# B's spread onto diagonals, whole or in quarters, in a selective scan with two FFNs and a windowed attention

### What does this kernel compute?

```python
x_dbl = jnp.einsum('bld,ed->ble', x, x_proj_w)
delta_r = x_dbl[..., :DT_RANK]                    # DT_RANK = 128
B = x_dbl[..., DT_RANK:DT_RANK + D_STATE]         # D_STATE = 16
C = x_dbl[..., DT_RANK + D_STATE:]
delta = softplus(jnp.einsum('blr,dr->bld', delta_r, dt_proj_w) + dt_proj_b)
A = -jnp.exp(A_log)
dA = jnp.exp(delta[..., None] * A[None, None])
dBu = (delta * u)[..., None] * B[:, :, None, :]   # u = x
def step(h, inp):
    dA_t, dBu_t, C_t = inp
    h = dA_t * h + dBu_t
    y_t = jnp.einsum('bdn,bn->bd', h, C_t)
    return (h, y_t)
...
x = layernorm(x + y + u * D)
x = layernorm(x + ffn_ternary(x))
x = layernorm(x + attention(x))
x = layernorm(x + ffn(x))
```

### Which lines change?

`b_diag` is laid out as four quarters, each with the four states of one `dBu.n`, and `b_tok` likewise. Each quarter is made by an operation of its own (128x512 in place of 128x2048) with its own semaphore, and `dBu.n` waits for quarter n alone. In VectorE's list the first sequence has quarter 0 where `b_diag` was and quarters 1 to 3 behind `state.3`; the second sequence has all four where `b_diag` was. A quarter of the second sequence waits for the matmuls of the first that read the same quarter. ScalarE's rounding of the ternary weights becomes a piece of its own (`round`), directly ahead of `ternary`, with the same two operations in the same place.

```diff
     "dve": """
-        0.P.relu 0.S.delta 0.P.b_diag 0.S.state.0 0.S.state.1 0.S.state.2 0.S.state.3 0.S.state.4 0.S.state.5
+        0.P.relu 0.S.delta 0.P.b_diag.0 0.S.state.0 0.S.state.1 0.S.state.2 0.S.state.3 0.P.b_diag.1
+        0.P.b_diag.2 0.P.b_diag.3 0.S.state.4 0.S.state.5 0.S.state.6 0.S.state.7 1.P.relu 0.S.state.8
...
-        0.S.scales.1 0.S.state.12 0.S.state.13 0.S.state.14 0.S.state.15 1.P.b_diag 0.S.prod.6 1.S.state.0
+        0.S.state.15 1.P.b_diag.0 1.P.b_diag.1 1.P.b_diag.2 1.P.b_diag.3 0.S.prod.6 1.S.state.0 1.S.state.1
...
-        b_diag = at_place("b_diag", [P, ROWS * NS, BLOCK], F32, at_weights2 + WEIGHT_BYTES)
+        b_diag = at_place("b_diag", [P, NS // QUAD, ROWS * QUAD, BLOCK], F32, at_weights2 + WEIGHT_BYTES)
...
-        b_tok = at_place("b_tok", [P, SEQS, ROWS, NS], F32, at_rd)
+        b_tok = at_place("b_tok", [P, SEQS, NS // QUAD, ROWS * QUAD], F32, at_rd)
...
-        bdg = sig("B_diagonals_made", 1)
+        bdg = [sig(f"B_diagonals_made_{q}", 1) for q in range(NS // QUAD)]
...
+            elif kind == "b_diag":
+
+                q = at[0]
+                btc.wait(eng, j, 1)
+                eng.wait_ge(s_block, 1)
+                if j:
+                    eng.wait_ge(s_made, q + 1)
+                eng.tensor_tensor(b_diag[:, q], b_tok[:, j, q].unsqueeze(2).broadcast_to([P, ROWS * QUAD, BLOCK]),
+                                  block_ident[:].unsqueeze(1).broadcast_to([P, ROWS * QUAD, BLOCK]), ALU.mult
+                                  ).then_inc(bdg[q].sem, 1)
...
-                elif kind == "b_diag":
-
-                    btc.wait(dve, j, 1)
-                    dve.wait_ge(s_block, 1)
-                    if j:
-                        dve.wait_ge(s_made, NS // QUAD)
-                    dve.tensor_tensor(b_diag[:], b_tok[:, j].rearrange("p a n -> p (a n)").unsqueeze(2)
-                                      .broadcast_to([P, ROWS * NS, BLOCK]),
-                                      block_ident[:].unsqueeze(1).broadcast_to([P, ROWS * NS, BLOCK]), ALU.mult
-                                      ).then_inc(bdg.sem, 1)
...
-                    bdg.wait(pe, j, 1)
+                    bdg[n].wait(pe, j, 1)
...
-                                                    b_diag[rows, a * NS + QUAD * n:a * NS + QUAD * (n + 1)],
+                                                    b_diag[rows, n, a * QUAD:(a + 1) * QUAD],
```

More of the change, by code:

```diff
@@ L74 @@
         0.S.dA.8 0.S.dA.9 0.S.dA.10 0.S.dA.11 0.S.sizes.1 0.S.dA.12 0.S.dA.13 0.S.dA.14 0.S.dA.15 0.S.sizes.2
[L75 to L88, removed]
@@ L89 @@
-        1.C.ffn.1.5 1.C.high.1 1.C.ffn.1.6 1.C.ffn.1.7 1.C.high.2 1.C.high.3
+        1.S.dA.0 1.P.b_turn 1.S.dA.1 1.S.dA.2 1.S.dA.3 1.P.du_turn 0.S.round.0 0.S.ternary.0 1.S.dA.4 1.S.dA.5
+        1.S.dA.6 1.S.dA.7 0.S.round.1 0.S.ternary.1 1.S.dA.8 0.A.turn.0 1.S.dA.9 1.S.dA.10 1.S.dA.11 0.A.ffn.0.0
+        1.S.dA.12 0.A.ffn.0.1 1.S.dA.13 1.S.dA.14 1.S.dA.15 0.A.high.0 0.A.ffn.0.2 0.A.ffn.0.3 0.S.round.2
+        0.S.ternary.2 0.A.ffn.0.4 0.A.ffn.0.5 0.A.high.1 0.A.ffn.0.6 0.A.ffn.0.7 0.A.high.2 0.A.high.3 0.S.qkv
@@ new lines @@
+        1.A.turn.0 1.S.high2.0 1.A.ffn.0.0 1.A.ffn.0.1 1.A.ffn.0.2 0.B.turn.1 1.A.ffn.0.3 1.A.ffn.0.4 1.A.high.0
+        1.A.ffn.0.5 0.B.k 1.A.high.1 0.B.q 1.A.ffn.0.6 1.A.ffn.0.7 1.A.high.2 0.B.score.0.0 0.B.score.0.1
+        0.B.score.0.2 0.B.score.0.3 0.B.score.1.0 0.B.score.1.1 0.B.score.1.2 0.B.score.1.3 0.B.score.2.0
+        0.B.ptrans.0.0 0.B.score.2.1 1.B.turn.1 0.B.ptrans.0.2 0.B.ptrans.1.0 0.B.ptrans.1.2 0.B.rd.0 1.B.k
+        0.B.score.2.2 0.B.score.2.3 1.B.q 0.B.ptrans.2.0 0.B.ptrans.2.2 0.B.ptrans.3.0 0.B.ptrans.3.2
@@ new lines @@
+        1.B.score.0.0 1.B.score.0.1 0.B.rd.1 1.B.score.0.2 1.B.score.0.3 1.B.score.1.0 1.B.score.1.1
+        1.B.score.1.2 1.B.score.1.3 1.B.ptrans.0.0 1.B.score.2.0 1.B.score.2.1 1.B.ptrans.0.2 1.B.ptrans.1.0
+        1.B.ptrans.1.2 0.C.turn.2 1.B.score.2.2 1.B.score.2.3 1.B.ptrans.2.0 1.B.ptrans.2.2 1.B.ptrans.3.0
+        1.B.ptrans.3.2 0.C.ffn.1.0 0.C.ffn.1.1 0.C.ffn.1.2 1.B.rd.0 1.B.rd.1 0.C.ffn.1.3 0.C.ffn.1.4 0.C.ffn.1.5
+        0.C.ffn.1.6 1.C.turn.2 0.C.ffn.1.7 1.C.ffn.1.0 1.C.ffn.1.1 1.C.ffn.1.2 1.C.ffn.1.3 1.C.ffn.1.4
@@ L90 @@
+        0.C.high.3 1.C.high.0 1.C.ffn.1.5 1.C.high.1 1.C.ffn.1.6 1.C.ffn.1.7 1.C.high.2 1.C.high.3
     """,
     "dve": """
-        0.P.relu 0.S.delta 0.P.b_diag 0.S.state.0 0.S.state.1 0.S.state.2 0.S.state.3 0.S.state.4 0.S.state.5
-        0.S.state.6 0.S.state.7 1.P.relu 0.S.state.8 0.S.state.9 0.S.state.10 0.S.state.11 0.S.scales.0
-        0.S.scales.1 0.S.state.12 0.S.state.13 0.S.state.14 0.S.state.15 1.P.b_diag 0.S.prod.6 1.S.state.0
-        1.S.state.1 1.S.state.2 1.S.state.3 0.A.norm.0 0.A.aggr.0 0.A.eps.0 1.S.state.4 1.S.state.5 0.A.apply.0
@@ L96 @@
[L96 to L115, removed]
@@ L116 @@
-        0.C.apply.3.1 1.C.apply.3.0 1.C.down.1.1 1.C.norm.3.1 1.C.aggr.3.1 1.C.eps.3.1 1.C.apply.3.1
+        0.P.relu 0.S.delta 0.P.b_diag.0 0.S.state.0 0.S.state.1 0.S.state.2 0.S.state.3 0.P.b_diag.1
+        0.P.b_diag.2 0.P.b_diag.3 0.S.state.4 0.S.state.5 0.S.state.6 0.S.state.7 1.P.relu 0.S.state.8
+        0.S.state.9 0.S.state.10 0.S.state.11 0.S.scales.0 0.S.scales.1 0.S.state.12 0.S.state.13 0.S.state.14
+        0.S.state.15 1.P.b_diag.0 1.P.b_diag.1 1.P.b_diag.2 1.P.b_diag.3 0.S.prod.6 1.S.state.0 1.S.state.1
@@ new lines @@
+        1.S.state.2 1.S.state.3 0.A.norm.0 0.A.aggr.0 0.A.eps.0 1.S.state.4 1.S.state.5 0.A.apply.0 1.S.state.6
+        1.S.state.7 0.S.scales.2 0.A.turn.0 1.S.state.8 1.S.state.9 1.S.state.10 1.S.state.11 0.A.ffn.0.0
+        0.A.ffn.0.1 0.A.gate.0.0 0.A.gate.0.1 1.S.state.12 1.S.state.13 1.S.state.14 1.S.state.15 0.A.ffn.0.2
+        0.A.ffn.0.3 0.A.gate.0.2 0.A.gate.0.3 0.A.ffn.0.4 0.A.ffn.0.5 0.A.gate.0.4 0.A.gate.0.5 0.A.ffn.0.6
+        0.A.ffn.0.7 0.A.gate.0.6 0.A.gate.0.7 1.A.norm.0 1.A.aggr.0 1.A.eps.0 1.A.apply.0 0.A.down.0.0
@@ new lines @@
+        1.A.turn.0 0.A.down.0.1 0.A.norm.1 0.A.aggr.1 1.A.ffn.0.0 0.A.eps.1 1.A.gate.0.0 1.A.ffn.0.1 0.A.apply.1
+        1.A.gate.0.1 1.A.ffn.0.2 1.A.gate.0.2 0.B.turn.1 1.A.ffn.0.3 1.A.ffn.0.4 1.A.gate.0.3 1.A.ffn.0.5
+        1.A.gate.0.4 1.A.gate.0.5 0.B.k 0.B.q 1.A.ffn.0.6 1.A.gate.0.6 1.A.ffn.0.7 0.B.score.0.0 0.B.score.0.1
+        0.B.score.0.2 1.A.gate.0.7 1.A.high.3 0.B.v 0.B.score.0.3 0.B.score.1.0 0.B.score.1.1 0.B.score.1.2
+        0.B.score.1.3 1.A.down.0.0 1.A.down.0.1 1.A.norm.1 1.A.aggr.1 1.A.eps.1 0.B.score.2.0 0.B.score.2.1
@@ new lines @@
+        1.A.apply.1 0.B.ptrans.0.1 0.B.ptrans.1.1 1.B.turn.1 0.B.score.2.2 0.B.score.2.3 1.S.low2.0 1.B.k
+        0.B.ptrans.2.1 1.B.q 0.B.ptrans.3.1 1.B.score.0.0 1.B.score.0.1 0.B.pv.0 1.S.high2.1 1.B.score.0.2
+        1.B.score.0.3 0.B.pv.1 1.B.v 1.B.score.1.0 1.B.score.1.1 1.B.score.1.2 1.B.score.1.3 0.B.out_proj
+        0.B.norm.2 0.B.aggr.2 0.B.eps.2 1.B.score.2.0 1.B.score.2.1 1.B.ptrans.0.1 0.B.apply.2 1.B.ptrans.1.1
+        1.B.score.2.2 1.B.score.2.3 0.C.turn.2 1.B.ptrans.2.1 1.B.ptrans.3.1 0.C.ffn.1.0 0.C.ffn.1.1 1.B.pv.0
@@ new lines @@
+        1.B.pv.1 0.C.ffn.1.2 0.C.ffn.1.3 1.B.out_proj 0.C.hidden.0 0.C.hidden.1 1.B.norm.2 0.C.ffn.1.4
+        1.B.aggr.2 0.C.high.0 1.B.eps.2 1.B.apply.2 0.C.high.1 0.C.ffn.1.5 0.C.ffn.1.6 1.C.turn.2 0.C.high.2
+        1.S.high2.2 1.S.low2.2 0.C.ffn.1.7 1.C.ffn.1.0 0.C.low.0 1.C.ffn.1.1 1.C.ffn.1.2 0.C.low.1 1.C.ffn.1.3
+        0.C.low.2 0.C.low.3 1.C.ffn.1.4 1.C.ffn.1.5 1.C.ffn.1.6 1.C.ffn.1.7 1.C.low.0 1.C.low.1 1.C.low.2
+        0.C.down.1.0 1.C.low.3 0.C.down.1.1 0.C.norm.3.0 0.C.aggr.3.0 0.C.norm.3.1 0.C.eps.3.0 0.C.aggr.3.1
@@ L117 @@
+        0.C.eps.3.1 1.C.down.1.0 1.C.norm.3.0 0.C.apply.3.0 1.C.aggr.3.0 1.C.eps.3.0 0.C.apply.3.1 1.C.apply.3.0
+        1.C.down.1.1 1.C.norm.3.1 1.C.aggr.3.1 1.C.eps.3.1 1.C.apply.3.1
     """,
@@ L154, with alone @@
 WARM_UP = 8
+def alone(which, *piece):
+    return piece in ORDERS[which]
 class Signal:
@@ L433, in await_bank @@
                 scn.wait(nc.tensor, SEQS - 1, NS)
-        def alone(which, *pieces_):
-            return all(p in ORDERS[which] for p in pieces_)
         def take(j, stage, *piece, part=0):
@@ L489, in shared @@
                 eng.wait_ge(c_in[g % SLOTS_C], 16 * (g // SLOTS_C + 1))
-                if (j or n) and not alone(which, ((g - 1) // NP, "S", kind, (g - 1) % NP)):
+                if (j or n) and not alone(which, (g - 1) // NP, "S", kind, (g - 1) % NP):
                     ch.wait(eng, j, n)
@@ L504, in shared @@
                                       ).then_inc(s_size[n], 1)
+            elif kind == "b_diag":
[7 more added lines that the diff above has]
+                                  ).then_inc(bdg[q].sem, 1)
+            elif kind == "round":
+                n = at[0]
+                eng.wait_ge(s_size[n], 1)
+                eng.wait_ge(s_scale, SCALE_STEPS * n + 2)
+                w, inv = w_raw[:, n], q_inv[:, n:n + 1]
+                if which == "act":
```

(11 more changed lines are left out.)

### What does the profiler show before the change?

One profiled execution on the slowest core, in us unless ns is written; L12 is line 12 of the kernel. 1 busy time (PEld: TensorE's weight loads), 2 busy tenths in 40 slices (PEclk: granted clock), 3 DMA queues, 4 the chain that ended last, 5 costly groups with the idle time before them and its releaser, 6 DMA issues.

```text
span 174.5 us, 3776 instructions; the slowest of 8 cores (172.4 to 174.5 us)
## 1 busy us (share of the span) xinstructions
PE 149.0 (85%) x1398; PEld 131.0 (75%) x1398; DVE 134.7 (77%) x261; ACT 121.6 (70%) x318; POOL 74.8 (43%) x60
## 2 busy tenths in 40 slices
PE   7975286767589998988999999999999996999990
PEld 2543276755389997978998888776989896999980
DVE  0266776989979999868789799898934478999953
ACT  2269998799995999737687998889976333376100
POOL 7100758690977689894235010036100012356131
PEclk9999576987957999999999999999999999999999
DMA  5879995232580000795000000000000000000011
GB/s 123 238 186 262 299 267 191 89 64 60 63 299 1 4 4 0 239 292 196 0 0 2 4 0 6 0 0 4 2 4 0 0 4 0 0 0 4 2 58 62
DMA packets 7810, 13.20 MB, mean 76 GB/s; under 512 B 688, under 2 KB 4464, under 8 KB 7792
## 3 DMA queue, kind: packets, MB, share of 16 engines
q1 hardware_dynamic: 7792, 12.96, 25.7%
HBM read 12.37 MB, written 0.59 MB: 74 GB/s over the span
## 4 chain that ended last, share of the span: by engine, by line
PE 66%; DVE 18%; issue 7%; ACT 6%; POOL 1%; POOLq 0%; DVEq 0%
PE ps L1028 29%; DVE hs L854 9%; PE ps L1142 7%; PE ps L1092 7%; PE ps L1197 6%; PE ps L1058 4%; DVE th L854 3%; ACT P L787 3%; PE ps L1222 2%; PE ps L1181 2%; PE ps L1004 2%; PE ps L1184 2%; PE ps L1109 2%; DVE b_diag L861 1%; PE ps L1052 1%
## 5 line engine op out<-in xcount | busy, mean ns | idle before, releaser
L854 DVE TENSOR_TENSOR_SCAN hs<-dA,ps 128x512 f32<-128x512 f32 x24 | 27.5, 1203 | 7.5 <-PE ps L1092 7.5
L716 ACT ACTIVATE dA<-delta,A_neg 128x255 f32<-128x255 f32 x64 | 27.7, 497 | 2.4 <-DVE hs L854 1.5
L492 POOL TENSOR_TENSOR hs<-hs,cs 128x1024 f32<-128x1024 f32 x9 | 21.2, 2368 | 17.2 <-DVE hs L854 17.1
L787 ACT ACTIVATE P<-ps,nb 128x128 f32<-128x128 f32 (+1 forms) x64 | 24.6, 467 | 2.6 <-DVE nb L964 2.6
L661 POOL TENSOR_TENSOR rstd<-var_eps,half_neg 128x2 f32<-128x2 f32 (+1 forms) x10 | 6.4, 644 | 38.0 <-DVE var_eps L886 37.9
L1092 PE MATMUL ps<-b_diag,du_tok 32*128 32x128 f32 x256 | 12.1, 339 | 10.9 <-DVE hs L854 6.9
L1092 PEld LDWEIGHTS ps<-b_diag,du_tok 32*128 32x128 f32 x256 | 10.5, 237 | 12.6 <-issue 10.1
L787 ACT ACTIVATION_READ_ACCUMULATOR P<-ps,nb 128x1 f32 x64 | 17.9, 280 | 0.0
L914 DVE SCALAR_TENSOR_TENSOR th<-th,ps 128x256 f32<-128x256 f32 x32 | 12.6, 414 | 3.7 <-ACT th L745 1.9
L1058 PE MATMUL ps<-ident,hs 128*128 128x128 f32 x96 | 15.4, 322 | 0.0
L524 POOL TENSOR_TENSOR h_lo<-hid,h_hi 128x512 fp32r<-128x512 f32 x8 | 10.3, 1284 | 9.6 <-ACT h_hi L454 7.6
(11 more groups left out here) (173 smaller groups left out, 487.1 us busy)
## 6 DMA issues: line engine op xcount, KB each, us to landing
cs<-bc_rows SPq DMA_DIRECT2D x10, 256.0 KB, 5.5
w_raw<-wupT SPq DMA_DIRECT2D x1, 1024.0 KB, 7.9
w_raw<-wgateT SPq DMA_DIRECT2D x1, 1024.0 KB, 7.3
gate<-bc_rows SPq DMA_DIRECT2D x4, 256.0 KB, 5.7
w_raw<-wdownT SPq DMA_DIRECT2D x1, 1024.0 KB, 11.3
w_gate<-wgT SPq DMA_DIRECT2D x1, 1024.0 KB, 7.3
w_up<-wuT SPq DMA_DIRECT2D x1, 1024.0 KB, 10.4
w_down<-wdT SPq DMA_DIRECT2D x1, 1024.0 KB, 10.7
```

Of the source, the lines that this page charges most:

```text
L492: eng.tensor_tensor(hs_slots[g % STATES], hs_slots[g % STATES], cs[g % SLOTS_C][:].unsqueeze(2).broadcast_to([P, 2, DH, T]), ALU.mult).the ...
L716: last = act.activation(dA[:, g % RING_DA, h, 1:], delta[j][:, h, 1:], ACT.Exp, scale=A_neg[:, h, i:i + 1])
L787: last = act.activation(dst, bank(j, "B", kind, b, part=r)[:, n * wid:(n + 1) * wid], ACT.Exp, bias=nb[:, j, q, g, r, m:m + 1], accum_out= ...
L854: dve.tensor_tensor_scan(flat, decay, g_out[:, i % QUAD], 0.0, ALU.mult, ALU.add).then_inc(scn.sem, 1)
```

### What were the times without the change?

| | before |
|---|---|
| median of 3 runs | 176.42 us (175.25 to 176.51) |
| the profiled execution, its time | 176.25 us |
| its span on the slowest core (core 4) | 174.5 us |
| spans of the 8 cores | 172.4 to 174.5 us |
| mean granted TensorE clock, core 4 / core 5 | 0.941 / 0.963 |
| busy on core 4: TensorE / VectorE / ScalarE / GpSimd | 85% / 77% / 70% / 43% |
| chain that ended last, by engine: TensorE / VectorE / ScalarE | 66% / 18% / 6% |
| of it, the scans (hs and th, L854) | 9% and 3% |
| of it, the dBu matmuls (L1092) | 7% |
| of it, b_diag (L861) | 1% |

### Faster or slower?

Slower: a run takes 1.8% more time than it did.

| | before | after |
|---|---|---|
| median | 176.39 us (175.25 to 176.51, 4 runs) | 179.19 us (178.94 to 179.66, 4 runs) |
| ratio, 95% interval | | 1.018 [1.0118, 1.0243] |
| span of the slowest core, profiled execution | 174.5 us | 177.2 us |
| mean of the 8 spans, profiled execution | 173.0 us | 174.8 us |

The changed kernel is 1.8% slower, 2.8 us.

A forecast was written before the change was run, and what follows sets the result against it. It took the selective scan, VectorE's scans and TensorE's dBu matmuls on one chain, to set the pace. First sequence -0.1 us and second +0.45 us sum to +0.35, taken as +0.2: 176.6 us, range 175.4 to 177.8.

The forecast's parts named there:

- The first dBu starts 0.8 us sooner, since a quarter is enough.: First sequence: quarter 0 takes 0.68 us against 2.29 for the spread; matmuls start about 14.0, 0.8 us sooner.
- The second quarter delays the second dBu by 0.68 us; quarters three and four lie under its 2.09 us and cost nothing.: First sequence, behind the fourth scan: quarter two gives back 0.68 us, three and four are free; net here -0.1 us.
- The second sequence costs 0.45 us.: Second sequence: four quarters take about 2.7 us for 2.27, so its first scan starts 0.45 us later.
- A slower kernel would come from TensorE's gaps: three more groups of 32 dBu matmuls at 2.09 us in place of 1.17, 179.2 us.: TensorE's gaps move, three more matmul groups run slow: +2.8 us, 179.2 us; slower by over 1% given 0.09.

### Why was the prediction wrong?

It forecast 176.6 us (175.4 to 177.8), within 1%, with 9 in 100 for slower by over 1%; the kernel took 179.19 us, 1.8% more.

The main cause: behind the fourth scan of the first sequence VectorE now makes quarters 1 to 3 of b_diag, beside GpSimd's first two products (scanned states times C). Both engines' operations read two operands from SBUF, and the two engines then take turns, a whole instruction at a time. On the slowest core quarters that take 0.68 us alone took 2.21 and 2.85 us, and over the eight cores the three took 4.2 to 5.6 us together where about 1.9 were due. With GpSimd's first product held back until they were made, and the change otherwise whole, the kernel took 176.41 us, no different from before (ratio 0.9992 [0.9947, 1.0037]). Three operations of that kind added to the kernel before in that place brought it to 179.74 us; with one operand taken from PSUM instead, they cost nothing (175.75 us).

Step by step:

- *The first dBu starts 0.8 us sooner, since a quarter is enough.* Held: the first scan starts 0.76 us sooner in the mean of the cores (14.86 us for 15.61).
- *The second quarter delays the second dBu by 0.68 us; quarters three and four lie under its 2.09 us and cost nothing.* This is the step that failed. Durations from a place without a product of GpSimd were carried to one with two. The second dBu started 5.4 to 6.8 us after the first scan in place of 4.70, and the fifth scan 8.6 to 10.0 us after it in place of 6.85, 2.56 us more in the mean. With GpSimd held back the step comes out: 5.24 and 7.39 us, a delay of 0.54 us in place of the 0.68 reckoned. The 2.56 us lost, less the 0.76 us gained, are the 1.80 us by which the mean fifth scan moved.
- *The second sequence costs 0.45 us.* Mis-sized, with no weight in the outcome: four quarters took 2.47 us, not 2.7, for 2.27 before. TensorE then no longer keeps the scan waiting (0.20 us before), so the way from the thirteenth scan of the first sequence to the first of the second is 7.99 to 8.00 us on all cores, for 8.07 us on six of the eight before. Nothing was lost there.
- *A slower kernel would come from TensorE's gaps: three more groups of 32 dBu matmuls at 2.09 us in place of 1.17, 179.2 us.* That this is nearly the measured time is luck. The eight groups of dBu matmuls took 11.40 us a core in the changed kernel and 11.35 before, and the slowest core has three at 2.09 us in both. TensorE's gap ahead of the second dBu was longer too with GpSimd held back (5.31 us against 4.76 before), and the loss was gone.

TensorE's pace has a share elsewhere, and how large it is stays open. On the slowest core only 1.27 us of the 2.7 us by which its span grew stand at the fifth scan; 1.42 us lie behind it, most of them in the first 24 FFN matmuls, which ran partly at half pace (4.56 us for 3.07 in the chain that ended last; mean granted clock of this core 0.928). The mean of the eight spans is 2.7 us longer over all runs (175.2 us for 172.5), and the traced delay of the fifth scan accounts for 1.8 of it. The lowest clock of a core was 0.927 or 0.928 in all four runs of the changed kernel, and 0.930 to 0.950 in 23 of the 25 runs of the kernel before. With the products held back the loss was gone, so a lower clock is no separate effect of the layout or of the number of operations. Whether the longer stand of TensorE brings it about was not tried by itself.

The Trainium skill, SBUF — State Buffer, section "Who interferes with whom", says of VectorE (DVE): "A DVE instruction with two SBUF inputs contends with a GpSimd instruction that reads SBUF". By the same section one with at most one such input, outside the modes that use VectorE's second port, does not. The runs agree on both: 5.17 us for three operations in the one case, 2.32 us in the other. By the Trainium skill, the same page, section "Summary: rules for kernel authors", the second to issue is blocked until the other's instruction is finished; here too the trace agrees, as quarter 1 ended 0.54 us behind the first product and quarter 2 0.55 us behind the second.

That the products stood there could be read before the prediction. In the kernel before, on core 4, the four scans end at 20.63 us and the fifth starts at 22.93, and GpSimd's two products lie over that gap, from 18.50 to 23.18 us:

```profile
16.08 4.55 DVE L854 TENSOR_TENSOR_SCAN hs<-dA,ps 128x512 f32<-128x512 f32 x4 [1.38 <-PE ps L1092]
...
18.50 4.68 POOL L492 TENSOR_TENSOR hs<-hs,cs 128x1024 f32<-128x1024 f32 x2 [13.62 <-DVE hs L854]
...
22.93 2.33 DVE L854 TENSOR_TENSOR_SCAN hs<-dA,ps 128x512 f32<-128x512 f32 x2 [2.29 <-PE ps L1092]
```

Only GpSimd's row had to be laid beside the place where the quarters were put.

### What carries over to other kernels?

Before an operation of VectorE is moved into an idle stretch of it, look at what GpSimd does there and where both read their operands: a duration holds only for a place with the same neighbour. An operation of VectorE with two SBUF operands had to wait here for the rest of GpSimd's instruction, whose two operands also lay in SBUF: up to 2.2 us on top of 0.68 us of work. One operand from PSUM, another place, or one wait on GpSimd avoided it. The wait showed up as a longer instruction, not as idle time, so compare the durations of equal instructions, above all the longest with the median.

### What did the runs show that was not expected?

- The exclusion goes in turns and costs both sides: while VectorE's three operations stood in line, GpSimd's pair of products took 5.11 to 5.13 us for 4.67 to 4.69 us, as quarter 1 slipped in between them.
- A small gain ahead of it made the loss no smaller: the scans came 0.76 us sooner, but on most cores the first product starts when the row of C lands, and it started only 0.28 us sooner in the mean (18.07 us for 18.35). The second dBu was tied to that product, and cores on which it came later after the first scan lost more (product at +2.42 us: fifth scan at +8.62; at +3.80: +9.99).
- With all four quarters made ahead of the first scan, where no product runs, a gain of 0.64 us at the fifth scan did not reach the metric (176.15 us). On six cores 0.4 to 0.8 us went by the ninth scan, and on all six the third dBu ran partly at half pace (1.61 to 1.99 us for 1.17). The mean of the eight spans still fell, from 172.5 to 171.9 us: what helps the mean core need not help the slowest.
